# A graph layer on one core: VectorE's logits of two steps on are placed ahead of the weights of visits 2 and 3

## The edit

In VectorE's step the call of `logits` for step n + 2 moves from the end of the step to the place behind the third sum, so the weights of visits 2 and 3 of step n + 1, the fourth sum of step n and the rescaling for step n + 1 come behind it. All instructions and their waits stay as they are.

```diff
                 if has(0):
                     add_sum(n, u, 2, d[2])
+                if has(2):
+                    logits(n + 2, nxt2, mixes)
                 if has(1):
                     weigh(n + 1, nxt, (2, 3), at)
                 if has(0):
                     add_sum(n, u, 3, d[3])
                 if has(1):
                     rescale_sum(n + 1, nxt, windows(DVE, n + 1)[0])
-                if has(2):
-                    logits(n + 2, nxt2, mixes)
```

## The program it belongs to

```python
def _gat_layer(x, W, al, ar, b, src, dst, apply_act):
    h = (x @ W).reshape(N_NODES, HEADS, HEAD_DIM)          # 6250, 8, 32
    el = jnp.einsum('nhd,hd->nh', h, al)
    er = jnp.einsum('nhd,hd->nh', h, ar)
    e = jax.nn.leaky_relu(el[src] + er[dst], negative_slope=NEG_SLOPE_ATTN)
    m = jax.ops.segment_max(e, dst, num_segments=N_NODES)
    ex = jnp.exp(e - m[dst])
    s = jax.ops.segment_sum(ex, dst, num_segments=N_NODES)
    a = ex / s[dst]
    msg = h[src] * a[:, :, None]
    out = jax.ops.segment_sum(msg, dst, num_segments=N_NODES)
    out = out + b.reshape(1, HEADS, HEAD_DIM)
    ...
```

## Where the time went without the edit

| quantity | before |
|---|---|
| median of 3 runs | 6961.86 us |
| profiled execution | 6962.18 us |
| its span | 6960.5 us |
| TensorE (PE) busy | 4890.4 us, 70% |
| VectorE (DVE) busy | 4967.2 us, 71% |
| ScalarE (ACT) busy | 3582.6 us, 51% |
| GpSimd (POOL) busy | 4872.3 us, 70% |
| granted TensorE clock, mean | 0.796 |

### Its profile

One profiled execution on the slowest core, in us unless ns is written; L12 is line 12 of the kernel. 1 busy time (PEld: TensorE's weight loads), 2 busy tenths in 40 slices (PEclk: granted clock), 3 DMA queues, 4 the chain that ended last, 5 costly groups with the idle time before them and its releaser, 6 DMA issues. The chain is left out here.

```text
span 6960.5 us, 125793 instructions
## 1 busy us (share of the span) xinstructions
PE 4890.4 (70%) x22528; PEld 3539.8 (51%) x22529; DVE 4967.2 (71%) x11921; ACT 3582.6 (51%) x9083; POOL 4872.3 (70%) x5109
## 2 busy tenths in 40 slices
PE   5777777777766677777777766677766777666475
PEld 3555555555545455555555545455545555444464
DVE  6777777777776677777777777667776776777734
ACT  4555556555544555555555554444444444444422
POOL 3777777777773777777777775677777777777542
PEclk8878777777788787878778788888878787887587
DMA  7555555555553555555555554555555555554335
GB/s 212 159 157 161 158 158 159 159 159 158 156 157 112 159 159 160 160 154 160 155 160 159 157 156 115 153 151 150 150 149 152 148 153 151 149 146 138 125 117 185
DMA packets 613032, 1068.08 MB, mean 153 GB/s; under 512 B 201770, under 2 KB 402710, under 8 KB 612634
## 3 DMA queue, kind: packets, MB, share of 16 engines
q0 software_dynamic: 246464, 697.34, 36.6%
q1 hardware_dynamic: 315306, 320.19, 14.8%
q10 hardware_dynamic: 50992, 48.10, 2.1%
HBM read 935.93 MB, written 129.10 MB: 153 GB/s over the span
## 5 line engine op out<-in xcount | busy, mean ns | idle before, releaser
L603 POOL DMA_INDIRECT g_rows<-rows_d,idx x4848 | 4603.4, 950 | 1558.9 <-issue 1440.2
L1110 PE MATMUL sum_ps<-weighted,hot 128*128 128x264 f32 x10848 | 3577.6, 478 | 6.7 <-DVE weighted L827 3.6
L1110 PEld LDWEIGHTS sum_ps<-weighted,hot 128*128 128x128 f32 x10848 | 2395.1, 236 | 484.3 <-issue 88.6
L959 ACT ACTIVATE square<-row,neg_loc 128x128 f32<-128x128 f32 x5424 | 1722.2, 388 | 152.1 <-ACT hot L962 25.3
L827 DVE TENSOR_TENSOR weighted<-g_rows,ex_ps 128x1024 f32<-128x1024 f32 x1356 | 1620.5, 1216 | 168.6 <-ACT ex_ps L975 168.6
L1073 PE MATMUL turn_ps<-ident,e 128*128 128x128 f32 x339 | 132.9, 392 | 1504.7 <-DVE e L761 1504.7
L962 ACT ACTIVATE hot<-square,one 128x512 f32<-128x512 f32 x1356 | 978.9, 722 | 151.4 <-ACT square L959 1.4
L968 ACT ACTIVATE resc<-ex_ps 128x8 f32<-128x8 f32 x339 | 60.1, 177 | 1662.4 <-PE ex_ps L1093 1662.4
L1073 PEld LDWEIGHTS turn_ps<-ident,e 128*128 128x128 f32 x339 | 55.0, 162 | 1680.2 <-issue 994.4
L845 DVE TENSOR_TENSOR acc<-acc,sum_ps 128x264 f32 x1356 | 575.8, 425 | 330.3 <-issue 281.8
L755 DVE TENSOR_TENSOR pre<-g_rows,er_ps 128x32 f32<-128x32 f32 x1356 | 207.7, 206 | 546.3 <-POOLq L587 307.2
(11 more groups left out here) (272 smaller groups left out, 5401.5 us busy)
## 6 DMA issues: line engine op xcount, KB each, us to landing
loc_row<-loc_d SPq DMA_DIRECT2D x339, 512.0 KB
g_rows<-rows_d,idx POOLq DMA_INDIRECT x4848
slots_d<-blank SPq DMA_DIRECT2D x226, 258.0 KB
flags<-flag_d SPq DMA_DIRECT2D x2712, 8.1 KB
m_xt<-xt_d ACTq DMA_DIRECT2D x147, 128.0 KB
x_slots<-slots_d SPq DMA_DIRECT2D x56, 258.0 KB, 2.8
rows_d<-g_rows SPq DMA_DIRECT2D x14, 924.0 KB, 4.2
c_y<-homes_d SPq DMA_DIRECT2D x14, 896.0 KB, 11.5
```

What stands on the lines that cost most here:

```text
L603: pool.indirect_dma_start(S.rows[:, at, :], None, T.rows_d[l], bass.IndirectOffsetOnAxis(ap=T.idx[:, u, k * LOT + j:k * LOT + j + 1].bitca ...
L959: nc.scalar.activation(S.square[:, j, :], T.row[:, :], ACT.Square, bias=at).then_inc(S.squared, 1)
L1110: i = nc.tensor.matmul(S.sum_ps[v % SUMS][:, 0:ROW], S.hot[:, u, t, :], S.weighted[:, u, t, :], start=(t % BT == 0), stop=(t % BT == BT - 1))
```

## On the chip

New time over old: 1.0018, so close to no change.

The kernel after takes 6978.93 us (median of 16 runs, 6974.1 to 6982.3) against 6964.98 us before (median of 16 runs, 6955.96 to 6973.16). The ratio is 1.0018, with a 95% interval of 1.0011 to 1.0025: slower by 14 us, a small loss that is clear of the noise.

The account below looks back on a forecast made before the run. GpSimd's gathers were taken to set the pace, VectorE close behind. Perhaps 10 us of stalls regained against 6 to 9 us lost at the pass ends summed to near zero: 6959 us, range 6932 to 6984.

Parts of the forecast that it names:

- GpSimd sets the pace of the edge passes, with VectorE close behind: In the edge passes, GpSimd's gathers and idle without releaser take 6044 us, 87% of the span; VectorE waits 307.2 us.
- The new order makes VectorE's step shorter, and that is hidden: In each step, TensorE gets logits 3.2 us sooner; the 138.1 us wait vanishes, mostly into longer waits for rows.
- Some 10 us of GpSimd's stalls come back: At GpSimd's gathers, about 20 us of 55.7 us waiting on VectorE's weighing is true stall; perhaps 10 us comes back.
- The ends of the passes lose 6 to 9 us: At each pass end, 3.2 us of weighing follows the logits, less the hidden turn: 2 to 3 us lost, three times.
- The strongest way to slower: GpSimd finds the ring full more often, 0.15 us in each of 339 steps: about 7013 us; slower over 0.3%: 0.11.

## Looking back

### Why the prediction was wrong

The prediction was 6959 us, a gain of about 3 us on the 6961.86 us known then, as the small rest of two terms (10 us gained in stalls of GpSimd, 6 to 9 us lost at the ends of the passes), in a range of 6932 to 6984 us. The time lies in the range, which is wide against both terms, but the kernel became slower, by 14 us on the medians (6964.98 to 6978.93 us) and with a ratio of 1.0018 (1.0011 to 1.0025). The main cause: the three ends of the passes, from the last gather to the last sum, take 83.2 us instead of 73.1 us, and nothing is gained elsewhere.

**GpSimd sets the pace of the edge passes, with VectorE close behind: right.** Each gather of 0.95 us is followed by 0.30 us of idle that nothing ends, 1.25 us a gather, 4848 times. In a run of the old order in which a quarter of the gathers was left out in most of each pass, the kernel took 6852.98 us instead of 6975.54 us. About 85 us of that came in pass 3, by the profiles; in passes 1 and 2 a step still took 18.04 and 18.03 us with fewer gathers, where it took 18.08 and 18.10 us with all, so there the two engines are nearly level before the change. The Trainium skill, "Perfetto Trace Analysis", section "Identifying the Most-Contended Engine", says that the most-contended engine is the one with the highest occupancy (for TensorE and the DMA it names other measures). Over the whole span of this trace that puts VectorE at 71% and GpSimd at 70%, and decides nothing. Read by pass it agrees with the runs: in 1100 us of pass 3 GpSimd is busy 824.6 us and VectorE 774.9 us, in 1080 us of pass 1, where the two are nearly level, they are at 807.2 and 816.9 us.

**The new order makes VectorE's step shorter, and that is hidden: right.** Its wait for the turned logits fell from 138.1 to 2.0 us, its waits inside the steps by 104 us in all, and steps stayed at 18.1 us. With a quarter of the gathers left out in both orders, the new one took 6785.94 us and the old one 6852.98 us: 67 us less, which the kernel can't show while GpSimd sets the pace.

**Some 10 us of GpSimd's stalls come back: wrong, and this is the step that turned the sign.** The prediction took 55.7 us of idle time that the profile puts down to VectorE's weighing, kept 20 us of it as true stalls, and gave half back. After the change only 28.5 us carry that name, but the idle time without a releaser rose from 1440.2 to 1462.0 us, and all idle time before the gathers stayed, 1558.9 and 1557.4 us. The first to the last gather of the three passes took 6135.0 us before and 6138.0 us after. The starts of neighbouring gathers lie 1.25 us apart by the median; where they lie over 0.1 us further apart, the excess adds up to 74 us before and 77 us after. So there was more stall than the 20 us of the prediction, and none of it came back although VectorE's own work took less time. What causes it the traces do not name.

**The ends of the passes lose 6 to 9 us: right, and it is the main cause.** In one profile of each the stretch from the last gather to the last sum grew by 3.3, 4.2 and 2.6 us, 10.1 us in all, from 73.1 to 83.2 us. What the prediction priced, the work between the last logits and the scan, grew by 8.0 us. When the last rows of a pass are on their way, GpSimd has nothing more to do, and VectorE's order decides. In the old order it had the weights of visits 2 and 3, a sum and the rescaling done by then and went from the logits to the next scan in 1.02 us; in the new order it sat idle first and did them behind the logits, 3.55 us (3.92 us in pass 1). The prediction had nothing for what follows: the turned maxima came 0.8 us later in all and the last sums 2.1 us, at a granted clock of TensorE of 0.75, 0.70 and 0.75 in the three ends instead of 0.80, 0.79 and 0.80. That the lower clock is what lengthened them was not tested. Two runs isolate it. With only the three last calls of 339 in the new place, the kernel took 6984.89 us, a ratio of 1.0013 (1.0004 to 1.0022) to the kernel before on the same chip, with ends of 82.9 us. With all but those three in the new place it took 6975.31 us, a ratio of 1.0004 (0.9995 to 1.0013), with ends of 74.3 us.

When the last rows come is told by the wait and not by the gather's own record: the last gather's record ends at 6455.99 us and VectorE starts on its rows at 6460.08 us. The Trainium skill, "Perfetto Trace Analysis", section "DMA Instruction — SWDGE (GPSIMD)", says that such a record ends when the descriptors are written, not when the data has moved; the 4.1 us between the two agree with it.

**The strongest way to slower was to be the ring, 0.15 us in each of 339 steps: not seen.** Steps 40 to 98 of the passes lasted 18.08, 18.10 and 18.12 us before and 18.09, 18.11 and 18.12 us after.

What stays open is about 4 us of the 14. In the pair of profiles they stand as 3.0 us in the gathering and 1.8 us ahead of the first gather, and the run with all but three calls in the new place is 1.0004 with an interval that holds 1; four of its 11 times are at 6982 to 6986 us, though, and the others at 6971 to 6978. One profile of each of the two runs points the same way as the pair: the gathering of the three passes took 6143.7 us with the new order in all but the last steps and 6138.1 us with the old order in all but the last. Whether the new order costs a few us in the steps too was not resolved.

### What to carry to other kernels

Reordering the engine behind the one that sets the pace gained nothing in the steady steps here, but it changes what is left to do when the last data arrives, once for every pass; put work that does not need the last arrival ahead of the wait for it, or leave the order of the last step as it was. Before a wait is counted as slack, take off what the engine spends there anyway: here some 1.66 us of each wait for rows, by the idle time in the places where the rows were already there, was its own reading of addresses. Stalls are to be measured as the sum of idle time before the engine that sets the pace, not by the name in which they are listed. And an engine's share of busy time is to be read pass by pass where the work of the passes differs.

### What the runs showed of the hardware that was not expected

The mean granted clock of TensorE fell with the new order of VectorE, although TensorE's own list of instructions is the same: 0.796 before and 0.753 after. It goes with the order of the many steps, not of the last ones: 0.753 with all but the three last calls moved, 0.796 with only those three moved; with a quarter of the gathers left out it was 0.807 in the old order and 0.762 in the new. The matmuls of the sums then took 497 ns instead of 478 ns on average. What TensorE did before shows in its waits: before, one long wait a step for the logits (1504.7 us in 339), and after, two shorter ones, 495.5 us for the logits and 974.2 us for the scanned maxima. In the steady steps the lower clock cost nothing that was measured: they took 18.1 us at either clock. With it VectorE's wait for the turned maxima rose by 105 us, some of which may be the clock. At the ends of the passes the clock was lower too where only the three last calls were moved, 0.70, 0.75 and 0.69 against 0.80, 0.79 and 0.80 before, and TensorE was busy 19.6, 18.7 and 19.0 us for the same 68 matmuls instead of 16.7, 17.0 and 16.7 us. How much of the kernel's loss that is was not measured.
